# Two graph layers on one core: row copies by a maximum, transfers in 112 and 13 rows, and three moved pieces of work

**Profiler page.** How to read it: one execution, slowest core, us unless ns; L and a number is a source line. 1 busy time by engine, 2 the same in 40 slices (tenths; PEclk the granted TensorE clock), 3 DMA queues, 4 the chain that set the end, 5 groups by cost and what they waited for, 6 DMA issues and landing times. The chain is left out here.

```text
span 8041.3 us, 177896 instructions
## 1 busy us (share of the span) xinstructions
PE 5355.3 (67%) x24080; PEld 3186.8 (40%) x24080; DVE 4281.7 (53%) x36231; ACT 4301.8 (53%) x33393; POOL 5517.2 (69%) x5724
## 2 busy tenths in 40 slices
PE   5666566666665666668985767776667677666766
PEld 3333333333333333337982434433334344434334
DVE  4555555555555555558984444444444444444444
ACT  3555555555555555556765555555555555555553
POOL 6777777777777777771003777777777777777774
PEclk8666666666666666668996555555555555555555
DMA  3333333333333333335661222222222222222221
GB/s 106 84 86 84 86 84 86 84 86 84 86 84 86 84 86 84 86 79 161 199 175 43 56 56 56 56 56 56 56 56 56 56 56 56 56 56 56 56 56 39
DMA packets 793626, 626.16 MB, mean 78 GB/s; under 512 B 538824, under 2 KB 619230, under 8 KB 791710
## 3 DMA queue, kind: packets, MB, share of 16 engines
q1 hardware_dynamic: 563108, 322.48, 15.1%
q0 software_dynamic: 182784, 190.44, 10.6%
q10 hardware_dynamic: 46450, 102.55, 3.8%
HBM read 505.87 MB, written 109.09 MB: 76 GB/s over the span
## 5 line engine op out<-in xcount | busy, mean ns | idle before, releaser
L1387 POOL DMA_INDIRECT X<-x_scratch,src_idx x2847 | 2735.6, 961 | 897.4 <-issue 849.9
L521 POOL DMA_INDIRECT Z<-in_x_dram,src_idx x2853 | 2734.3, 958 | 889.2 <-issue 862.6
L236 ACT ACTIVATE a_rows_by_act<-table 64x4 uint8 x15488 | 1529.3, 189 | 964.2 <-issue 964.2
L236 ACT ACTIVATE rows_by_act<-table 64x4 uint8 x15872 | 1567.1, 189 | 816.7 <-issue 816.6
L239 DVE COPY rows_by_dve<-table 64x4 uint8 x15872 | 1224.7, 193 | 951.9 <-issue 950.5
L576 PE MATMUL PS<-ident,Z 128*128 128x128 f32 x2853 | 633.3, 370 | 1406.1 <-DMA Z<-in_x_dram,src_idx 1373.0
L239 DVE COPY a_rows_by_dve<-table 64x4 uint8 x15488 | 1201.7, 193 | 589.2 <-issue 588.9
L1412 PE MATMUL PS<-X,ident 128*128 128x320 f32 x942 | 645.9, 787 | 1062.2 <-DMA X<-x_scratch,src_idx 1062.2
L609 PE MATMUL PS<-ZT,W_sb 128*64 128x320 f32 x2500 | 1306.7, 670 | 0.0
L576 PEld LDWEIGHTS PS<-ident,Z 128*128 128x128 f32 x2853 | 432.4, 186 | 1670.6 <-issue 1189.8
L1398 PE MATMUL PS<-E,ident 128*128 128x320 f32 x1250 | 879.5, 806 | 1.7 <-ACT table L1470 1.7
(11 more groups left out here) (161 smaller groups left out, 4396.4 us busy)
## 6 DMA issues: line engine op xcount, KB each, us to landing
Z<-in_edge_attr_dram SPq DMA_DIRECT2D x625, 160.0 KB
E<-in_edge_attr_dram SPq DMA_DIRECT2D x625, 160.0 KB, 2.2
h_scratch<-h_ring ACTq DMA_DIRECT2D x312, 320.0 KB
hT<-h_scratch SPq DMA_DIRECT2D x312, 320.0 KB, 3.3
rows_sent<-in_x_dram SPq DMA_DIRECT2D x3840, 0.2 KB
rows_sent<-x_scratch SPq DMA_DIRECT2D x3840, 0.2 KB
Z<-in_x_dram,src_idx POOLq DMA_INDIRECT x2853
X<-x_scratch,src_idx POOLq DMA_INDIRECT x2847
```

The lines of the kernel that those rows point to most:

```text
L236: return nc.scalar.activation(to, of, ACT.Copy)
L521: nc.gpsimd.indirect_dma_start(out=Z[:, r, j, 0:D], out_offset=None, in_=x, in_offset=bass.IndirectOffsetOnAxis(ap=src_idx[:, n:n + 1], ax ...
L1387: nc.gpsimd.indirect_dma_start(out=X[:, r, j, :], out_offset=None, in_=x1_dram, in_offset=bass.IndirectOffsetOnAxis(ap=src_idx[:, n:n + 1] ...
```

**Starting point.**

- median of the runs: 8042.92 us
- profiled execution, its time / its span: 8043.11 us / 8041.3 us
- busy: PE / DVE / ACT / POOL: 5355.3 / 4281.7 / 4301.8 / 5517.2 us
- gathers of the first stage, 2853: 0.958 us each, idle before them 889 us in all
- gathers of the last edge stage, 2847: 0.961 us each, idle before them 897 us in all
- POOL busy from 5500 to 6500 us: 759.17 us, 791 gathers
- SyncE issuing the load of x (3.2 MB): from 2.46 us, 25.59 us
- GpSimd's clearing of the sums in `table`: from 3647.78 us, 10.55 us
- the last write of x1 by DVE: from 4313.94 us, 3.31 us
- the last write of the output by DVE: from 8026.77 us, 1.49 us

**Computes.**

```
# layer 0
msg = silu(batchnorm(concat(x[src], edge) @ W1 + b1))      # statistics over all edges
agg = segment_sum(msg, dst) / max(count(dst), 1)
h2  = silu(batchnorm(concat(x, agg) @ W2 + b2))            # statistics over all nodes
x1  = layernorm(x + h2)
# layer 1
msg = relu(x1[src] + edge)
agg = segment_sum(msg, dst)
out = layernorm(x1 + relu(((1 + eps) * x1 + agg) @ W3.T + b3))
```

**Change tried.** It does five things. Node and index transfers of 125 rows are issued as one of 112 and one of 13 rows. VectorE's column copies are a `tensor_reduce` with max over an added axis of length one. The load of x leaves the first block and is issued behind ten edge loads of the first stage. The statistics of the first 620 groups are aggregated when the last five groups begin, and those of the last five are aggregated at the end and merged. h2 is computed for chunks of 500 neighbouring nodes, each chunk when the quarters that it lies in are multiplied, and the shares of quarter 0 are loaded first. The diff, cut to its core:

```diff
--- before.py
+++ after.py
@@ -99,6 +99,11 @@
     counts_dram = nc.dram_tensor("counts_scratch", (NODES,), fp32, kind="Internal").ap()
     shares_dram = nc.dram_tensor("shares_scratch", (NODES,), fp32, kind="Internal").ap()
     x1_v = x1_dram.rearrange("(p t) c -> p (t c)", p=NP)
+
+    def halves_of_rows(engine, to, of, landed):
+
+        engine.dma_start(to[0:112], of[0:112]).then_inc(landed, 16)
+        engine.dma_start(to[112:NP], of[112:NP]).then_inc(landed, 16)
 
     def col(v):
         return v.rearrange("(a b) -> a b", b=1)
@@ -236,7 +241,7 @@
             return nc.scalar.activation(to, of, ACT.Copy)
 
         def by_dve(to, of):
-            return nc.vector.tensor_copy(to, of)
+            return nc.vector.tensor_reduce(to, of.unsqueeze(2), AX, ALU.max)
 
         def outside(dve, chain, cur, rel, base, parts):
 
@@ -325,10 +330,9 @@
                 with nc.Block() as block:
                     @block.sync
                     def _(sp):
-                        sp.dma_start(src_rows[:, :], src_v).then_inc(s_src, 16)
-                        sp.dma_start(dst_rows[:, :], dst_v).then_inc(s_dst, 16)
+                        halves_of_rows(sp, src_rows, src_v, s_src)
+                        halves_of_rows(sp, dst_rows, dst_v, s_dst)
                         sp.dma_start(base_in[:, :], first_v, allow_slow_non_contiguous=True).then_inc(s_first, 16)
-                        sp.dma_start(x_nodes[:, :], x_v.rearrange("p t c -> p (t c)")).then_inc(s_x, 16)
                         sp.wait_ge(at_made, 3)
                         sp.dma_start(copied_at_dram, at_rows[:, :, :]).then_inc(copied_at_stored, 16)
 
@@ -372,7 +376,7 @@
                     @block.vector
                     def _(dve):
                         nc.vector.memset(table[:, TABLE_POOL:], 0.0)
-                        dve.wait_ge(s_src, 16)
+                        dve.wait_ge(s_src, 32)
                         for q in range(S):
                             part = src_rows[:, q * EG:(q + 1) * EG]
                             nc.vector.tensor_copy(part.bitcast(fp32), part).then_inc(src_float, 1)
@@ -400,6 +404,8 @@
             h_ring = sb(here, "h_ring", [P, 5, EG])
             stats = sb(here, "stats", [P, G * 6])
             moments = sb(here, "moments", [P, 2])
+            early = sb(here, "early_moments", [P, 2])
+            EARLY = G - S
             mean = sb(here, "mean", [P, 1])
             off = sb(here, "off", [P, 1])
             var = sb(here, "var", [P, 1])
@@ -486,6 +492,7 @@
                     def body(k, slots):
                         for s in range(slots):
                             if isinstance(k, int) and k == 0 and s == RING:
+                                halves_of_rows(sp, x_nodes, x_v.rearrange("p t c -> p (t c)"), s_x)
                                 sp.wait_ge(copied_at_stored, 16)
                                 for row in range(2):
                                     sp.dma_start(copied_at[row * PERIODS:(row + 1) * PERIODS, :, :],
@@ -590,7 +597,7 @@
                     def turn_x(k, s):
 
                         if chunks_of(k, s):
-                            pe.wait_ge(s_x, 16)
+                            pe.wait_ge(s_x, 32)
                             pe.wait_ge(zt_taken, s + 1)
                         for c in chunks_of(k, s):
                             for u in range(2):
@@ -686,7 +693,7 @@
                 def _(dve):
                     chain = Chain(dve, prep_chain)
                     nc.vector.memset(ones_bf[:, :], 1.0)
-                    dve.wait_ge(s_dst, 16)
+                    dve.wait_ge(s_dst, 32)
                     nc.vector.tensor_copy(dst_rows[:, :].bitcast(fp32), dst_rows[:, :]).then_inc(dst_float, 1)
                     dve.wait_ge(s_first, 16)
                     nc.vector.tensor_copy(base_row[:, :, 0:S], base_in[:, :].rearrange("o (sb q) -> o sb q", q=S))
@@ -759,6 +766,9 @@
 
                     def body(k, slots):
                         firsts = {}
+                        if slots < BODY:
+                            dve.wait_ge(stats_done, EARLY)
+                            nc.vector.bn_aggr(early[:, :], stats[:, 0:6 * EARLY])
                         for q in range(slots // 2):
                             for t in range(-(-2 * q // S), (2 * q + 1) // S + 1):
                                 firsts[t] = load_pair_windows(dve, at(k, 4, t), t % 2)
@@ -810,7 +820,14 @@
                     dve.sem_inc(counts_done, 1)
                     chain = Chain(dve, a_chain)
                     dve.wait_ge(stats_done, G)
-                    nc.vector.bn_aggr(moments[:, :], stats[:, :]).then_inc(mean_in, 1)
+                    chain.link(nc.vector.bn_aggr(moments[:, :], stats[:, 6 * EARLY:6 * G]))
+                    chain.link(nc.vector.tensor_tensor(moments[:, :], moments[:, :], early[:, :], ALU.subtract))
+                    chain.link(nc.vector.tensor_tensor(off[:, :], moments[:, 0:1], moments[:, 0:1], ALU.mult))
+                    chain.link(nc.vector.scalar_tensor_tensor(early[:, :], moments[:, :], (G - EARLY) / G, early[:, :],
+                                                              ALU.mult, ALU.add))
+                    nc.vector.tensor_copy(moments[:, 0:1], early[:, 0:1]).then_inc(mean_in, 1)
+                    chain.link(nc.vector.scalar_tensor_tensor(moments[:, 1:2], off[:, :], (G - EARLY) * EARLY / G ** 2,
+                                                              early[:, 1:2], ALU.mult, ALU.add))
                     dve.wait_ge(mean_put, 1)
                     chain.link(nc.vector.tensor_copy(mean[:, :], PS[:, 6, 0:1]))
                     chain.link(nc.vector.tensor_tensor(off[:, :], moments[:, 0:1], mean[:, :], ALU.subtract))
@@ -1175,15 +1192,15 @@
                             sp.wait_ge(x1_by_pool, i + 1)
                         else:
                             sp.wait_ge(x1_by_dve, i + 1 - POOL_PIECES)
-                        sp.dma_start(x1_v[:, i * PT * D:(i + 1) * PT * D],
-                                     x_nodes[:, i * PT * D:(i + 1) * PT * D]).then_inc(x1_stored, 16)
-                    sp.wait_ge(x1_stored, 16 * PIECES)
+                        halves_of_rows(sp, x1_v[:, i * PT * D:(i + 1) * PT * D], x_nodes[:, i * PT * D:(i + 1) * PT * D],
+                                       x1_stored)
+                    sp.wait_ge(x1_stored, 32 * PIECES)
 
                 @block.gpsimd
                 def _(pool):
 
 
-                    for n in (3, 0, 1, 2):
+                    for n in (0, 3, 1, 2):
                         pool.dma_start(shares[D:P, n, :],
                                        shares_dram[n * QUARTER:(n + 1) * QUARTER].partition_broadcast(D)
                                        ).then_inc(shares_in[n], 16)
@@ -1204,19 +1221,16 @@
                 @block.tensor
                 def _(pe):
 
-                    pe.wait_ge(means_done, 3)
-                    pe.wait_ge(last_mean_done, 1)
-                    def turn(i):
-                        for s in range(S):
-                            if not isinstance(i, int):
-                                pe.wait_ge(h2_ready, (i - 1) * S + s + 1)
-                            nc.tensor.matmul(PS[0:D, s, 0:CN].rearrange("f (t p) -> f t p", t=CT),
-                                             W2_sb[:, :], table_t[:, ds((i * S + s) * CT, CT), :],
-                                             start=True, stop=True).then_inc(h2_put, 1)
-
-                    turn(0)
-                    with pe.Fori(1, PIECES) as i:
-                        turn(i)
+                    for c in range(CHUNKS):
+                        quarters = -(-(c + 1) * CN // QUARTER)
+                        pe.wait_ge(means_done, min(quarters, 3))
+                        if quarters == 4:
+                            pe.wait_ge(last_mean_done, 1)
+                        if c >= S:
+                            pe.wait_ge(h2_ready, c + 1 - S)
+                        nc.tensor.matmul(PS[0:D, c % S, 0:CN], W2_sb[:, :], table[:, c * CN:(c + 1) * CN],
+                                         start=True, stop=True).then_inc(h2_put, 1)
+
                     pe.wait_ge(h2_ready, CHUNKS)
                     for i in range(PIECES):
                         if i >= 2:
@@ -1234,8 +1248,7 @@
                         for s in range(S):
                             act.wait_ge(h2_put, i * S + s + 1)
                             carry_wait(act)
-                            act.activation(table_t[0:D, ds((i * S + s) * CT, CT), :],
-                                           PS[0:D, s, 0:CN].rearrange("f (t p) -> f t p", t=CT),
+                            act.activation(table[0:D, ds((i * S + s) * CN, CN)], PS[0:D, s, 0:CN],
                                            ACT.Identity, bias=b2c[:, :]).then_inc(h2_ready, 1)
 
                     turn(0)
@@ -1277,7 +1290,7 @@
                         for s in range(S):
                             k = i * S + s
```

(8 more changed lines are left out.)

**Outcome.** The kernel now needs 1.1% less time.

The changed kernel takes 7955.99 us (median, 7953.12 to 7957.99) against 8042.88 us, a ratio of 0.9892 with a 95% interval of 0.9875 to 0.9909.

What follows compares the result with a forecast made beforehand. The prediction took both gather stages to be bound by GpSimd issuing one gather after another, with the gain in the joints between stages: 9 + 16 + 7 + 12 + 1 = 45 us less, 7998 us, range 7972 to 8020 us.

Steps and rivals of the forecast that it cites:

- a copy does not lengthen a gather; so maxima are worth 0 to 10 us: Column copies in the gather stages: copying by a maximum should give the gathers nothing, 10 us at best.
- The matmuls of h2 begin 12 us earlier: minus 12: Node stage: the h2 matmuls may start behind the first product, TensorE then has work throughout, 12 us less.
- the length taken for the 50 matmuls: Node stage: the 50 matmuls of h2 take 44.17 us, behind three products of 12.82 us in all.
- The aggregation at the end is on the path, and taking it early gives 0 to 3 us: End of first gather stage: aggregation of 17.08 us is on the path; early one ends near 3666, minus 0 to 3.
- Transfers of 125 rows are slow: minus 9, 16 and 7: Transfers at 104 GB/s, 250 with all engines: first gather minus 9, x1 store minus 16, last output store minus 7.
- Part of the 9 us at the start comes from the load of x that leaves the first block: Kernel start: the first gather also waits for SyncE's 25.6 us issue of the node load, which moves away: minus 9.
- The way to the other side, a maximum slower than a copy on VectorE: Last stage: a maximum costs 0.11 us more, 32 add 3.5 us against 3.3 idle; about 8115 us, chance of slower 0.04.

**Why the forecast had the direction and not the size.**

The kernel became 87 us faster, 8042.88 to 7955.99 us, where 45 us were forecast. The largest causes of the measured gain are the node matmuls that now read neighbouring elements (21 us), VectorE's comparison that now holds up fewer gathers (28 us: 21 in the last edge stage and 7 in the first), and the transfers in 112 and 13 rows (36 us in three places). The early start of h2 adds some 8 to 10 us, and the early aggregation takes back 9 us. The forecast had only the transfers and the early start. What carried the time out of its range, 16 us below the lower end, are two costs that it took to be nothing: the comparison's hold on the gathers and the stride of the matmuls.

- **Both gather stages are bound by GpSimd's gathers, and a copy does not lengthen a gather; so maxima are worth 0 to 10 us.** The premises held: GpSimd issues one gather after another, and gathers beside copies take 0.94 us in the traces. The conclusion failed, and this is the first step that did. A gather takes up to 0.42 us longer when VectorE's one-hot comparison, which reads two tensors in SBUF, starts within about 0.25 us before or 0.15 us after the gather's start: it waits for the comparison's end. Before the change this cost 46 us in the last edge stage and 37 us in the first, after it 26 and 29 us. The copies stand ahead of the comparison in VectorE's order, so their length decides when it starts. A run of 32 maxima takes 2.12 us, one of 32 copies 2.37 to 2.73 us. With plain copies put back alone the kernel took 7991.6 us, 36 us more; with maxima put alone into the kernel before it took 8002.7 us, 40 us less. With five more maxima behind each 32, as long as copies, it took 7978.8 us and the last edge stage 3608.5 us in place of 3581.9, so the length acts and not the form. With the comparison's window in PSUM the stage took 3559 us with either form. The forecast had seen this collision in the timeline, and left out that the change moves it. In the first stage the 7 us are not the maxima's in the changed kernel: with plain copies put back it took 3592.2 us, less than 3596.7.
- **The matmuls of h2 begin 12 us earlier: minus 12.** The early start was worth 10 us: counted from the first share's load the first matmul began 13.3 us earlier, but TensorE then waited 3.7 us for the next product, where the forecast had it at work throughout. With all waits ahead of the first matmul the time between the gather stages grew from 672.7 to 683.1 us. The second step that failed is the length taken for the 50 matmuls, 44.17 us as before. The forecast took the new chunks as another order of the same work. Read as neighbours, the 500 elements take half as long: 22.86 us for all 50, against 44.17 us with the stride of 400 bytes put back, another 21 us. The granted clock was 0.93 in both of these runs. The Trainium skill has this rule, in "Advanced Engine Details and Errata", section "SBUF Cachelines": reads that go to another 16-byte line each time pay a penalty. With that the trace agrees, by a factor of 1.9.
- **The aggregation at the end is on the path, and taking it early gives 0 to 3 us.** Wrong on both counts. The stage ends with the last gather, the counts' store and GpSimd's clearing of 10.55 us, and then 8.6 us to the next stage; this held to 0.01 us in three traces. The aggregation of 17 us runs beside that, and the work behind it ends 1.7 us before the next stage starts. The early one holds VectorE for 16.93 us while the last five groups arrive, so the counts are ready later: the clearing began 23.20 us behind the last gather, and 11.62 us with one aggregation at the end. That version took 7938.8 us, 17 us less, of which 11.6 us are this wait (10.2 us are left at the start of the last edge stage). The forecast had seen the delay, but compared the end with before in clock time (3666 us) and not counted from the last gather, which itself now came 16 us earlier.
- **Transfers of 125 rows are slow: minus 9, 16 and 7.** Right in mechanism and size: 8.8, 18.6 and 8.2 us. While x1 is stored the rate rose from 106 to 267 GB/s, where 250 had been estimated, and the last write of the output stood 4.9 us before the end instead of 13.0. With 125 rows in one piece again the kernel took 7997.9 us, 42 us more.
- **Part of the 9 us at the start comes from the load of x that leaves the first block.** Wrong. With that load put back, in two pieces, the first gather started at 21.3 us and the kernel took 7952.9 us; with 125 rows in one piece and the load moved away it started at 29.5 us. All of it is the rows.
- **The way to the other side, a maximum slower than a copy on VectorE,** did not happen. It assumed that a maximum costs 0.11 us more than a copy, which no run shows; measured were 139 ns for a maximum and 193 ns for a copy. Its 8115 us do not quite follow from its terms either: 0.2 us on each of the 496 runs of 32 in the last stage, on top of 7998 us, would be some 8097 us.

What stays open: why copies bring the comparison so often into the span around a gather's start (250 and 292 gathers) and maxima seldom (95 and 107). The runs show that the step's length decides it, not a rule by which another length could be told to be good. The first stage shows it: with copies it took 3603.7 us in the kernel before and 3592.2 us in the changed one, and there the five more maxima made it shorter, 3590.6 against 3596.7 us.

**What to carry to other kernels.**

Where one engine issues the same instruction thousands of times, look at the spread of its lengths and not only the mean, and see what stands beside the long ones; then take the collision away (here one operand moved to PSUM) in place of shifting it. Ask of every reordering what the stride of each operand becomes. Before work is moved ahead of a stage's end, count both paths from the event that releases them, here the last gather.

**What the runs showed of the hardware that was not expected.**

- A 128x240 comparison of 0.39 us with both inputs in SBUF lengthened a gather by as much as 0.42 us, but only when it started within about 0.25 us before or 0.15 us after the gather's start. The gather then ended 0.82 us after the comparison's end. Gathers that started beside copies of 4 bytes on 64 partitions took 1.4 to 1.8 ns over 944 ns on average, those beside neither 1.3 to 1.4 ns, and with the window in PSUM no gather was lengthened by more than 20 ns.
- Some 0.3 us more or less in each run of 32 on VectorE, which has 2 us of idle time in front of it, moved the kernel by 23 to 40 us.
- A float32 matmul with 500 columns took 0.883 us with elements 400 bytes apart and 0.457 us with neighbouring ones. ScalarE's pass over a chunk went from 1.13 to 0.67 us, and VectorE's statistics from 1.03 to 0.66 us.
- A run of 32 maxima over an axis of one took 2.12 us, 64 ns from one start to the next; 32 plain copies of the same 4 bytes took 2.44 us in the middle, 73 ns from one start to the next.
